# Retention stage: turns three slots behind the rotation, scores beside the turns, values placed by two engines

### What does this kernel compute?

```python
HEADS, HEAD = 16, 8
def retention_forward(Q, K, V):            # Q: normalised x, K = V = ctx_1024
    q = _xpos(split(Q, HEAD), downscale=False)   # x * cos + rot * sin
    k = _xpos(split(K, HEAD), downscale=True)
    v = split(V, HEAD)
    D = _decay_mask(S, _gammas(HEADS).astype(Q.dtype))
    scores = jnp.einsum('bhsd,bhtd->bhst', q, k) * D[None]
    out = jnp.einsum('bhst,bhtd->bhsd', scores, v)
    return out.transpose(0, 2, 1, 3).reshape(B, S, HEADS * HEAD)
```

### What does the change do?

TensorE turns a group at lag 8 instead of 5, weighs at lag 17 instead of 14 and makes scores at lag 15 instead of 12; the scores of a group's first tile come right behind the turns in their slot, ahead of the weighing, those of the other three tiles behind the weighing as before. VectorE's addition stays at lag 5, ahead of the other steps of the slot. ScalarE's and VectorE's later steps move by three slots with TensorE's. ScalarE places the upper 64 rows of the values, GpSimd the lower 64.

```diff
                 def fetch_values(i, s, r):
                     if i >= NS:
-                        sp.wait_ge(q["val"], 2 * (i - NS + 1))
+                        sp.wait_ge(q["val"], i - NS + 1)
+                        sp.wait_ge(q["val_low"], i - NS + 1)
...
-                straight([(0, fetch), (9, fetch_values)], NS)
+                straight([(0, fetch), (12, fetch_values)], NS)
...
-                straight([(2, by_group(rstd)), (1, by_group(cosines)), (3, by_group(sines)), (4, by_group(add))], NS)
+
+                def place_low(i, s, r):
+                    pool.wait_ge(values_in[s], 32 * r + 32)
+                    if i >= NS:
+                        pool.wait_ge(q["out"], i - NS + 1)
+                    pool.tensor_copy(val_wide[0:S, s, :, :, 0],
+                                     values[0:S, s].rearrange("p b (j r d) -> p b j r d", r=2, d=HD)[:, :, :, 0])\
+                        .then_inc(q["val_low"], 1)
+                pool.wait_ge(q["zeros"], NS)
+                straight([(2, by_group(rstd)), (1, by_group(cosines)), (3, by_group(sines)), (4, by_group(add)),
+                          (15, place_low)], NS)
...
-                straight([(3, by_group(negated_mean)), (13, decays), (0, moments), (5, by_group(add)), (4, by_group(rotate)),
-                          (15, final), (1, aggregate), (1, by_group(variance))], NS)
+                straight([(5, by_group(add)), (3, by_group(negated_mean)), (16, decays), (0, moments), (4, by_group(rotate)),
+                          (18, final), (1, aggregate), (1, by_group(variance))], NS)
...
-                    for half in range(2):
-                        rows = slice(half * S, (half + 1) * S)
-                        act.activation(val_wide[rows, s, :, :, half],
-                                       values[rows, s].rearrange("p b (j r d) -> p b j r d", r=2, d=HD)[:, :, :, half],
-                                       ACT.Copy).then_inc(q["val"], 1)
+                    act.activation(val_wide[S:P, s, :, :, 1],
+                                   values[S:P, s].rearrange("p b (j r d) -> p b j r d", r=2, d=HD)[:, :, :, 1],
+                                   ACT.Copy).then_inc(q["val"], 1)
                 act.wait_ge(q["zeros"], NS)
-                straight([(3, by_group(normalise)), (5, by_group(keep_k)), (6, by_group(widen(0))),
-                          (8, by_group(widen(HALF // 2))), (12, place_values)], NS)
+                straight([(8, by_group(keep_k)), (9, by_group(widen(0))), (10, by_group(widen(HALF // 2))),
+                          (3, by_group(normalise)), (15, place_high)], NS)
...
-                    pe.wait_ge(q["val"], 2 * i + 2)
+                    pe.wait_ge(q["val"], i + 1)
+                    pe.wait_ge(q["val_low"], i + 1)
...
+                def scores_early(i, s, r):
+                    if i % N == 0:
+                        scores(i, s, r)
+
+                def scores_late(i, s, r):
+                    if i % N:
+                        scores(i, s, r)
...
-                straight([(5, by_group(turns)), (14, weigh), (12, scores)], NS)
+                straight([(8, by_group(turns)), (15, scores_early), (17, weigh), (15, scores_late)], NS)
```

More of the change, by code:

```diff
@@ L1135, in retention @@
         q = k.sems("re", "consts", "stats", "moments", "var_eps", "rstd", "nmr", "xhat", "q_cos", "q_sin", "qr",
-                   "k_cos", "k_sin", "kr", "q_turned", "k_turned", "wide", "kT", "scores", "zeros", "probs", "val",
+                   "k_cos", "k_sin", "kr", "q_turned", "k_turned", "wide", "kT", "scores", "zeros", "probs", "val", "val_low",
                    "out", "x")
@@ L1290, in widen, with place_high @@
                     return step
-                def place_values(i, s, r):
+                def place_high(i, s, r):
                     act.wait_ge(values_in[s], 32 * r + 32)
```

### What did one profiled run look like?

One profiled execution on the slowest core, in us unless ns is written; L12 is line 12 of the kernel. 1 busy time (PEld: TensorE's weight loads), 2 busy tenths in 40 slices (PEclk: granted clock), 3 DMA queues, 4 the chain that ended last, 5 costly groups with the idle time before them and its releaser, 6 DMA issues.

```text
span 3475.8 us, 79778 instructions
## 1 busy us (share of the span) xinstructions
PE 3105.6 (89%) x24902; PEld 2261.2 (65%) x24902; DVE 2808.7 (81%) x9292; ACT 2371.4 (68%) x7645; POOL 2304.7 (66%) x3092
## 2 busy tenths in 40 slices
PE   6944999469976699949999999999999999999998
PEld 3522777346644377737777777777777777777776
DVE  4455999655569799858998888988888898998897
ACT  2355666765569666646777777777777777777776
POOL 1246999442339766606777777777777777777777
PEclk9999999655567799969999999999999999999999
DMA  1101000011100011140000000000000000000000
GB/s 53 56 5 19 17 16 15 1 52 48 44 14 1 12 31 29 30 122 5 8 8 8 8 8 8 8 7 8 8 8 7 8 8 8 8 8 8 8 7 5
DMA packets 134372, 63.80 MB, mean 18 GB/s; under 512 B 21824, under 2 KB 133568, under 8 KB 133952
## 3 DMA queue, kind: packets, MB, share of 16 engines
q1 hardware_dynamic: 133952, 58.70, 6.1%
HBM read 41.81 MB, written 8.45 MB: 14 GB/s over the span
## 4 chain that ended last, share of the span: by engine, by line
PE 54%; DVE 1%; POOL 0%; ACT 0%; issue 0%; DMA 0%; POOLq 0%; SPq 0%; DVEq 0%; ACTq 0%
PE ps_sw_a L2044 22%; PE ps_sw_d L2044 21%; PE ps_sw_w L2086 4%; PE ps_sw_w L2073 3%; PE ps_sw_s L2059 2%; PE ps_sw_s L2097 2%; PE ps_sw_m L2064 1%; PE ps_sw_m L2052 0%; ACT sw_scaled L1832 0%; DVE sw_o_part L1946 0%; DVE sw_v_part L1946 0%; DMA sw_x<-scratch_x 0%; POOL sw_o_rest L1795 0%; POOL sw_o_rest L1798 0%; ACT sw_probs L1881 0%
## 5 line engine op out<-in xcount | busy, mean ns | idle before, releaser
L1832 ACT ACTIVATE sw_scaled<-ps_sw_a,sw_gate_o 128x128 f32<-128x128 f32 x2048 | 620.3, 447 | 252.2 <-PE ps_sw_a L2044 244.1
L1832 ACT ACTIVATE sw_scaled<-ps_sw_a,sw_gate_v 128x128 f32<-128x128 f32 x2048 | 597.6, 450 | 205.3 <-PE ps_sw_a L2044 205.1
L1946 DVE SCALAR_TENSOR_TENSOR sw_o_part<-ps_sw_d,sw_gate_o,sw_o_part 128x128 f32<-128x128 f32 x1920 | 555.3, 338 | 60.4 <-PE ps_sw_d L2044 59.4
L1771 POOL TENSOR_TENSOR sw_v_pair<-sw_v_part,sw_scaled 128x256 f32<-128x256 f32 x512 | 378.5, 739 | 158.5 <-DVE sw_v_part L1946 101.8
L1946 DVE SCALAR_TENSOR_TENSOR sw_v_part<-ps_sw_d,sw_gate_v,sw_scaled 128x128 f32<-128x128 f32 x1024 | 305.1, 339 | 128.8 <-PE ps_sw_d L2044 108.0
L1795 POOL TENSOR_TENSOR sw_o_rest<-sw_o_rest,sw_scaled 128x256 f32<-128x256 f32 x384 | 285.1, 742 | 155.4 <-ACT sw_scaled L1832 117.8
L1946 DVE SCALAR_TENSOR_TENSOR sw_v_part<-ps_sw_d,sw_gate_v,sw_v_part 128x128 f32<-128x128 f32 x1024 | 305.1, 339 | 0.0
L1798 POOL TENSOR_TENSOR sw_o_rest<-sw_o_rest,sw_scaled 128x256 f32<-128x256 f32 x384 | 282.7, 736 | 30.1
L1776 POOL TENSOR_TENSOR sw_v<-sw_v_pair 128x128 f32<-128x128 f32 x512 | 242.3, 473 | 40.2
L920 POOL TENSOR_TENSOR at_key_wide<-at_keyT,c_half_heads 128x1024 f32<-128x1024 f32 x128 | 242.5, 1895 | 4.2 <-ACT at_keyT L1017 4.2
L2044 PE MATMUL ps_sw_a<-sw_v_high,sw_xT_high 128*128 128x512 f32 x512 | 235.3, 460 | 0.4 <-ACT sw_scaled L1832 0.3
(11 more groups left out here) (317 smaller groups left out, 8875.7 us busy)
## 6 DMA issues: line engine op xcount, KB each, us to landing
at_ctxT<-ctx_T SPq DMA_DIRECT2D x128, 64.0 KB, 1.8
re_values<-in_ctx SPq DMA_DIRECT2D x128, 64.0 KB, 2.3
x<-in_x SPq DMA_DIRECT2D x64, 64.0 KB, 1.8
l_ctx<-in_ctx SPq DMA_DIRECT2D x64, 64.0 KB, 1.9
re_ctx<-in_ctx SPq DMA_DIRECT2D x16, 256.0 KB, 3.0
scratch_x<-x SPq DMA_DIRECT2D x64, 64.0 KB, 1.8
swp_staged<-in_L_ffn_v_w SPq DMA_DIRECT2D x8, 512.0 KB, 5.5
swp_staged<-in_L_ffn_o_w SPq DMA_DIRECT2D x8, 512.0 KB, 6.9
```

Of the source, the lines that this page charges most:

```text
L1771: pool.tensor_tensor(v_pair[:, h % 2], v_part[:, h], scaled[:, h % 4, 2:4], ALU.add)\
L1832: act.activation(scaled[:, h % 4, e], ps_a[h % 2][:, e], ACT.Copy, scale=gates[:, s, h, HALF_E + e:HALF_E + e + 1]).then_inc(a_scaled[kind ...
L1946: dve.scalar_tensor_tensor(out=acc[:, e % 2], in0=ps_d[h % 2][:, e], scalar=gates[:, s, h, e:e + 1], in1=before, op0=ALU.mult, op1=ALU.add ...
```

### What were the times without the change?

| | |
|---|---|
| median of 3 runs | 3468.21 us |
| the profiled execution | 3477.59 us, span 3475.8 us |
| PE, DVE, ACT, POOL busy over the span | 89%, 81%, 68%, 66% |
| retention, first scores to last weighing | 740 to 1000 us of the span |
| in 765:990, PE, DVE, ACT, POOL busy | 207.25, 119.49, 120.20, 60.35 us of 225 |
| in 765:990, granted TensorE clock | 0.59 |
| in 765:990, waits: VectorE's decays for PE's scores | 105.1 us |
| in 765:990, waits: PE's query turns for DVE's re_qr | 17.8 us in 13 waits |

### What happened to the run time?

Change in run time: -2.4%.

The kernel after takes 3383.34 us (median of 4 runs, 3380.26 to 3386.34), the kernel before 3469.33 us in the same comparison (3465.86 to 3473.59): 86 us less, a ratio of 0.9755 with a 95% interval of 0.974 to 0.9769. The whole saving lies in the retention stage, which now runs at TensorE's full clock but for its first 8 us.

A forecast was written before the change was run, and what follows sets the result against it. VectorE was to bound the retention stage at full clock: sixteen groups of 10.4 us, 166 us against 260, 94 us less; 15 us given back for two groups at half clock, about 79 us gained: 3389 us, range 3366 to 3455.

The forecast's parts named there:

- The two terms: Retention stage: TensorE's wait gone, about 14 us at half clock, and the larger term, full granted clock in most groups.
- the missing wait: TensorE's idle ahead of the query turns should go: about 13 groups by 1.1 us, 14 us, or 3454 us.
- the idle loses the clock: Retention stage before: each full-clock stretch seen ends soon after TensorE's idle ahead of the query turns.
- scores, turns and scores in one stretch lift it: New TensorE order, scores, both turns, next tile's scores without a gap: full clock expected in most groups.
- VectorE as the bound: Retention stage at full clock: VectorE becomes the bound at 10.4 us a group, against TensorE's 9.5 us.
- VectorE's work would stay what it was: Retention stage: VectorE's 7.93 of 9.10 us busy before, scaled from 11.97 us to 10.4 us a group after.
- I take two groups' worth at half clock, 15 us given back: Retention stage: two groups' worth still at half clock, taking 15 us off the 94 us gain.
- The three more slots ahead of the first weighing: Three more slots ahead of the first scores lengthen the start; counted only within the slower case, not sized alone.
- a slower kernel: Rival: half clock stays, GpSimd's copies hurt VectorE or keys, longer start, together above 14 us: about 3480 us; slower 0.03.
- The placing: Retention stage: ScalarE loses half of placing the values, GpSimd gains it; neither lies on the path.

### Why was the prediction right?

The forecast was 3389 us, 3366 to 3455; the time is 3383.34 us.

**The main cause is TensorE's granted clock in the retention stage.** It rose from a mean of 0.59 to 0.97 of 2.4 GHz, and the stage, from its first weighing to its last, went from 257.2 to 159.7 us. Two runs show it from both sides. With only VectorE's addition put back behind its decays, so that TensorE idles some 2 us ahead of each group's query turns again, the stage took 261.1 us at 0.59 and the kernel 3466.14 to 3488.11 us, where the kernel before took 3457.07 to 3478.03: no gain at all. In the kernel before, with 12 needless transpositions of the identity in that idle, the stage took 187.3 us at 0.96 and the kernel 3410.91 to 3421.71 us.

**The two terms.** The prediction put the missing wait at 14 us if the clock stayed at half, and the clock above it. The traces split the 97.5 us of the stage so: 69.9 us come with the clock, while the needless transpositions and a wait of 1.07 us keep a group at 11.97 us, as at full clock before (257.2 to 187.3), and the other 27.6 us with both gone (187.3 to 159.7). The latter is 11.97 - 10.21 = 1.76 us a group, 26 us in 15 groups; the rest is small, and both stages have one short stretch at half clock. By the medians of whole kernels the transpositions bring 53 of the 86 us.

**That the idle loses the clock** was said and is shown. In the kernel with the idle put back, the scores behind a 2.02 us idle took 1.96 us instead of 1.11, and 2.00 and 1.97 us at the two other groups whose turns met such an idle at full clock. It doesn't keep the clock from rising: in the same trace the clock rose behind such an idle three times, only to fall at the next one. In the kernel before, with the transpositions, an idle of 1.07 us a group lost it once.

**That scores, turns and scores in one stretch lift it** was said, and two runs bear it out by the spread of their times. With all scores behind the weighing the clock was 0.50 for 143.6 us of the stage in the profiled execution, then 1.00, and the time was anything from 3384.87 to 3442.39 us. With eight needless transpositions filling the stretch up, it was 3384.70 to 3386.12 us, as with the change. What the prediction didn't see is that the first rise needs the longer stretch only in some executions: in the profiled one of the changed kernel it came during the query turns at 756.35 us, ahead of the scores behind them, and with ScalarE placing all values it came right behind those scores, at 710.5 us. With the long stretch all 12 executions of three kernels show an early rise, by their times, and with the short one only one of four; why the shorter stretch lifts the clock at one time and not at another is not shown.

The Trainium skill, "TensorE: Matmul & The Clock Gate", section "What's actually happening", says that the gate is set by how busy TensorE has been recently, and that there are two states, 1.2 and 2.4 GHz. The traces agree on the two levels, 0.50 and 1.00. Busy in the sense of the profile is not enough, though: 143.58 us busy of 143.60 left the clock at 0.50 while scores, turns and weighing alternated.

**VectorE as the bound** came out by luck. Forecast 10.4 us a group, measured 10.21, with VectorE busy 10.18 of it. But the 10.4 was scaled up from a window of 9.10 us in which VectorE happened to be dense (7.93 us). Over one whole group at full clock it was busy 9.04 of 11.97 us before, less than TensorE's 9.56, and 10.18 of 10.21 after:

```profile
804.56:816.53 11.97, 9.56 (x200) 7.11 (x200) 9.04 (x23) 9.35 (x22) 5.14 (x5) 1.00 0.23 64
```

```profile
802.79:813.00 10.21, 9.48 (x201) 7.19 (x201) 10.18 (x23) 8.32 (x18) 6.53 (x9) 1.00 0.28 80
```

(Window in us, its length; busy us and instructions of TensorE, its weight loads, VectorE, ScalarE, GpSimd; granted clock; DMA share; GB/s.) The step that failed in this term is that VectorE's work would stay what it was: the tiny operation that makes the negated mean took 1.36 us where its median was 0.13 us before. It started at 804.53 us, under a pair of GpSimd's operations on the keys (804.24 to 805.87), and ended with it at 805.89. Nor is VectorE's work the whole bound: with all values placed by ScalarE it was busy 9.59 of the 10.10 us from 742.00 to 752.10, and the stage was no longer (159.1 us). What else keeps a group above TensorE's 9.5 us is open; the wait that the trace shows there is TensorE's own, 0.63 us a group for VectorE's update of x.

The Trainium skill, "SBUF — State Buffer", section "SBUF: two separate sides", says that a VectorE operation with two SBUF inputs and a GpSimd operation that reads SBUF exclude each other. This row agrees with it in part: the end is GpSimd's end, but of the second of its two operations, past the end of the first at 805.07. No run here was made to test it.

**What was mis-sized.** The step "I take two groups' worth at half clock, 15 us given back" was too large: after a wait of 5.0 us ahead of the first weighing the clock was 0.50 from about 748 to 756 us, less than half a group's period of 18.3 us, and never again in the stage. Eight microseconds at half clock cost about 4 us, an estimate (half of them). The three more slots ahead of the first weighing, told only as part of the way to a slower kernel, did cost: it starts 5.4 us later, and at 746.7 and 746.9 us in two other kernels with these lags, where the kernel before had 742.5. The two errors go opposite ways and partly cancel, so the forecast of 79 us gained stands beside 86.

**The placing.** That neither ScalarE's nor GpSimd's share of it lies on the path holds: with all values placed by ScalarE the kernel took 3384.27 to 3384.99 us in three of four executions, as the changed one does, and the stage 159.1 us in the profiled one.

### What carries over to other kernels?

Ahead of costing a TensorE stage, look at its granted clock: where it is half, a small idle each period can cost many times its length (here 1.1 to 2.4 us, where a group takes 18.30 us at half clock and 11.97 at full), and a half-clock stage that is "100% busy" may have a factor to give. Remove the idle to keep the clock, and see that it also comes up early: here scores, both turns and scores in one stretch did that each time, while with the scores behind the weighing it came up late in three of four executions. A cheap test is to fill the idle with needless transpositions: if the kernel gets faster though TensorE has more to do, the clock is the cause. Run it several times, since a schedule that reaches full clock only by luck shows as scatter. And take an engine's work a period over a whole period, not over a window that happens to be dense.

### What was not expected of the hardware?

- A stage can sit at half clock for 143.6 us with TensorE busy all the time, and then hold full clock for the remaining 69.8 us with the same steps in the same order: what made it change over is not shown.
- Idle of 1.07 us in each group of 11.97 us left the clock at full nearly always (0.96 over the stage, one fall, at about 873 us); idle of 2.02 us lost it each of the three times that turns at full clock met it.
- VectorE's operation on 4 columns, 0.13 us by its median in the kernel before, had a mean of 1.401 us over 13 instances in the stage after (the line of re_nmr between 745 and 885 us). The stage took the same time when ScalarE placed all values, where that operation had a mean of 0.407 us but the first product of the query rotation 1.155 us: the delay moves among VectorE's operations.
